# Spectral mix with two channel groups' weights on the diagonal of one 64x64 stationary

### What is the reference?

```python
M1 = 20; M2 = 20
def _spectral_conv(x, w):
    B, Cin, H, W = x.shape
    x_ft = jnp.fft.rfft2(x, norm='ortho')
    out = jnp.einsum('bixy,ioxy->boxy', x_ft[:, :, :M1, :M2], w.astype(x_ft.dtype))
    out_ft = jnp.zeros((B, w.shape[1], H, W // 2 + 1), dtype=x_ft.dtype)
    out_ft = out_ft.at[:, :, :M1, :M2].set(out)
    return jnp.fft.irfft2(out_ft, s=(H, W), norm='ortho')

for sw, cw, cb in ((sw0, cw0, cb0), (sw1, cw1, cb1), (sw2, cw2, cb2), (sw3, cw3, cb3)):
    x1 = _spectral_conv(x, sw)
    x2 = jnp.einsum('bchw,oc->bohw', x, cw) + cb[None, :, None, None]
    x = _gelu(x1 + x2)
```

### What does the change do?

In groups 1 to 7 a mode takes two matmuls in place of four. The stationary of one is 64x64: the 32x32 weights of two partition blocks stand on its diagonal, and the rest is zero, from a memset of the whole buffer at the start. The first group keeps four matmuls of 32x32, on slices of the same buffer. The zeros double the room that a weight takes, and the buffer keeps its size, so each of its two parts now holds ten modes of a chunk, half of it. Each half is loaded by four DMAs, one for a partition block, whose rows of 128 bytes are written 256 bytes apart. A part is loaded again as soon as its half has been used: the first half raises a semaphore of its own, the second the semaphore that ends the chunk. A fence and a wait for weights now stand ahead of each half.

```diff
+HM = MODES // 2
+SIDE_BY_SIDE = 2
-        SW = sb("SW", [128, 2, MODES, WID])
+        SW = sb("SW", [128, 2, HM, SIDE_BY_SIDE * WID])
...
-        def sp_chunk(e, l, c):
-            e.dma_start(SW[:, c % 2, :, :].rearrange("p m o -> p (m o)"), sw[bass.ds((l * CHUNKS + c) * 128, 128), :]).then_inc(sw_in[c % 2], 16)
+        def sp_half(e, l, n):
+            for a in range(Q4):
+                e.dma_start(SW[32 * a:32 * a + 32, n % 2, :, WID * (a % SIDE_BY_SIDE):WID * (a % SIDE_BY_SIDE) + WID],
+                            sw[bass.ds((l * CHUNKS + n // 2) * 128 + 32 * a, 32), HM * WID * (n % 2):HM * WID * (n % 2 + 1)].rearrange("i (m o) -> i m o", o=WID)).then_inc(sw_in[n % 2], 16)
...
-            sp_chunk(e, l, 0)
-            sp_chunk(e, l, 1)
+            sp_half(e, l, 0)
+            sp_half(e, l, 1)
...
-            for c in range(2, CHUNKS):
+            for c in range(1, CHUNKS):
                 yield c - 0.8
-
-                e.wait_ge(mm_full, CREDIT + mm_layer(g, l) + GB * F_T + c - 1)
-                sp_chunk(e, l, c)
+                e.wait_ge(sw_used, (g * LAYERS + l) * CHUNKS + c)
+                sp_half(e, l, 2 * c)
+                yield c - 0.4
+                e.wait_ge(mm_full, CREDIT + mm_layer(g, l) + GB * F_T + c)
+                sp_half(e, l, 2 * c + 1)
...
         def t_mix(e, g, l):
             mb = mm_layer(g, l) + GB * F_T
+            beside = 1 if isinstance(g, int) and g == 0 else SIDE_BY_SIDE
...
-                per_layer = (CHUNKS + 1 - c % 2) // 2
-                e.wait_ge(sw_in[c % 2], 16 * (per_layer * (g * LAYERS + l) + c // 2 + 1))
                 p = mm_slot(e, mb, c)
-                fence(e)
                 pv = p[:, 0:Q4 * GB * MODES * 2].rearrange("p (q m r) -> p q m r", q=Q4 * GB, r=2)
-                for k in range(MODES):
-                    for a in range(Q4):
-                        r = slice(32 * a, 32 * a + 32)
-                        m = e.matmul(pv[r, :, k, :], SW[r, c % 2, k, :], Sv[r, :, c * MODES + k, :], start=True, stop=True)
-                m.then_inc(mm_full, 1)
+                for half in range(2):
+                    e.wait_ge(sw_in[half], 16 * Q4 * (CHUNKS * (g * LAYERS + l) + c + 1))
+                    fence(e)
+                    for k in range(HM * half, HM * half + HM):
+                        for a in range(0, Q4, beside):
+                            r = slice(32 * a, 32 * a + 32 * beside)
+                            w = WID * (a % SIDE_BY_SIDE)
+                            m = e.matmul(pv[r, :, k, :], SW[r, half, k % HM, w:w + WID * beside], Sv[r, :, c * MODES + k, :], start=True, stop=True)
+                    m.then_inc(mm_full if half else sw_used, 1)
...
-                for t in (FW0, FW1, FW2, CONV, KB, ONES, RS, OHS, AREA4):
+                for t in (FW0, FW1, FW2, CONV, KB, ONES, RS, OHS, AREA4, SW):
                     e.memset(t[:], 1.0 if t is ONES else 0.0).then_inc(zeroed, 1)
```

More of the change, by code:

```diff
@@ L273, in early_fusion @@
         tokenizer_in, const_in, zeroed = sem("tokenizer_weights_in"), sem("mixer_weights_in"), sem("buffers_zeroed")
-        coords_in = sem("coords_in"); sw_in = [sem("sw_in0"), sem("sw_in1")]; conv_in = sem("conv_in")
+        sw_used = sem("sw_first_half_used"); coords_in = sem("coords_in"); sw_in = [sem("sw_in0"), sem("sw_in1")]; conv_in = sem("conv_in")
         tp_full = sem("turned"); tp_out = sem("turned_out"); mm_full = sem("multiplied_full"); mm_out = sem("multiplied_out")
@@ L579, in sp_setup @@
             e.sem_inc(row_out, 16)
-            e.wait_ge(zeroed, 9)
+            e.wait_ge(zeroed, 10)
             def load(d, s, **k):
@@ L1382, in before @@
                 e.sem_inc(mm_out, CREDIT); e.sem_inc(mm_full, CREDIT)
-                e.wait_ge(tokenizer_in, 16 * N_TOKENIZER); e.wait_ge(zeroed, 9)
+                e.wait_ge(tokenizer_in, 16 * N_TOKENIZER); e.wait_ge(zeroed, 10)
             def mixers(e):
-                e.wait_ge(const_in, 16 * NLOADS); e.wait_ge(zeroed, 10)
+                e.wait_ge(const_in, 16 * NLOADS); e.wait_ge(zeroed, 11)
             before(e)
```

### Where does the old version spend its time?

One profiled execution on the slowest core, in us unless ns is written; L12 is line 12 of the kernel. 1 busy time (PEld: TensorE's weight loads), 2 busy tenths in 40 slices (PEclk: granted clock), 3 DMA queues, 4 the chain that ended last, 5 costly groups with the idle time before them and its releaser, 6 DMA issues.

```text
span 12613.9 us, 153588 instructions
## 1 busy us (share of the span) xinstructions
PE 6531.4 (52%) x51536; PEld 4693.7 (37%) x51536; DVE 5012.7 (40%) x16213; ACT 3311.2 (26%) x9869; POOL 5926.6 (47%) x6157
## 2 busy tenths in 40 slices
PE   7747464556645566365654646546465554424103
PEld 6435343433434434243333433434343433313102
DVE  1343625345252533525345253352524435252512
ACT  2122222223222222222222222222222223222222
POOL 0054445445454444545455444444444445555563
PEclk7655655556555555555555555555555556555555
DMA  1011111111111111111111111111111111111111
GB/s 30 6 45 34 40 36 41 39 39 39 38 40 37 39 37 37 43 34 41 36 39 40 35 40 39 39 38 37 37 41 40 39 37 39 39 41 39 39 48 26
DMA packets 251313, 474.14 MB, mean 38 GB/s; under 512 B 130470, under 2 KB 130974, under 8 KB 250143
## 3 DMA queue, kind: packets, MB, share of 16 engines
q0 software_dynamic: 196608, 403.05, 12.1%
q1 hardware_dynamic: 53856, 60.52, 1.7%
HBM read 461.04 MB, written 2.10 MB: 37 GB/s over the span
## 4 chain that ended last, share of the span: by engine, by line
PE 27%; issue 26%; another core or an unknown queue 22%; DVE 16%; DVEq 5%; ACT 4%; DMA 0%; SPq 0%; ACTq 0%; POOL 0%; POOLq 0%
PE MM L430 4%; DVE KV L868 3%; PE PB L1126 2%; PE PB L1099 2%; ACT GATH L861 2%; PE PB L1164 2%; DVEq L843 2%; PE PB L1123 1%; PE PB L1140 1%; PE PB L1154 1%; PE MM L384 1%; DVE I L806 1%; DVE PF L844 1%; PE MM L407 1%
## 5 line engine op out<-in xcount | busy, mean ns | idle before, releaser
L637 POOL DMA_INDIRECT GATH<-in_table,IDX x6144 | 5923.0, 964 | 6556.4 <-DVE KV L868 4087.7
L861 ACT ACTIVATE GATH<-GATH,WT 128x128 f32<-128x128 f32 x6144 | 1905.2, 391 | 217.9 <-issue 217.3
L868 DVE TENSOR_REDUCE KV<-GATH 128x128 f32<-128x2048 f32 x384 | 1391.3, 3623 | 699.7 <-ACT GATH L861 424.9
L430 PE MATMUL MM<-SPEC,SW 32*32 32x8 f32 x25600 | 609.9, 196 | 1750.2 <-issue 1697.1
L430 PEld LDWEIGHTS MM<-SPEC,SW 32*32 32x32 f32 x25600 | 516.1, 148 | 1861.8 <-issue 1855.7
L539 DVE COPY TURN<-TP 80x512 f32<-80x512 f32 (+1 forms) x512 | 346.9, 684 | 978.4 <-remote 526.8
L498 ACT ACTIVATE SPEC<-MM 128x160 f32<-128x160 f32 x320 | 96.2, 301 | 2295.1 <-PE MM L430 1416.3
L384 PE MATMUL MM<-F,TURN 128*128 128x80 f32 x2048 | 429.4, 379 | 515.7 <-DVE TURN L539 440.6
L498 ACT ACTIVATE U<-MM 128x320 f32<-128x320 f32 (+1 forms) x416 | 219.8, 528 | 1801.5 <-remote 935.6
L384 PEld LDWEIGHTS MM<-F,TURN 128*128 128x128 f32 x2048 | 397.3, 288 | 582.8 <-issue 365.2
L469 PEld LDWEIGHTS MM<-G,TURN 80*128 80x128 f32 x2048 | 341.6, 240 | 542.4 <-DVE TURN L539 288.5
(11 more groups left out here) (201 smaller groups left out, 11252.9 us busy)
## 6 DMA issues: line engine op xcount, KB each, us to landing
GATH<-in_table,IDX POOLq DMA_INDIRECT x6144
SW<-in_sw SPq DMA_DIRECT2D x160, 320.0 KB
CONV<-in_cwb SPq DMA_DIRECT2D x128, 4.0 KB
CONV<-in_cwb SPq DMA_DIRECT2D x128, 0.1 KB
U<-in_xT SPq DMA_DIRECT2D x16, 96.0 KB
out<-OUTB SPq DMA_DIRECT2D x16, 96.0 KB
W1E<-in_w SPq DMA_DIRECT2D x1, 520.0 KB
W2E<-in_w SPq DMA_DIRECT2D x1, 512.0 KB
```

What stands on the lines that cost most here:

```text
L430: m = e.matmul(pv[r, :, k, :], SW[r, c % 2, k, :], Sv[r, :, c * MODES + k, :], start=True, stop=True)
L637: e.indirect_dma_start(GATH[:, r, k, :], None, table, bass.IndirectOffsetOnAxis(IDX[:, u // H, u % H, k:k + 1], 0)).then_inc(gath[r], 16)
L861: m = e.activation(GATH[:, r, k, :], GATH[:, r, k, :], ACT.Copy, scale=WT[:, u // H, u % H, k:k + 1])
L868: e.tensor_reduce(KV[:, u // H, u % H, :], GATH[:, u % RING, :, :].rearrange("p k d -> p d k"), AX.X, ALU.add).then_inc(S["gather_free"], 1)
```

### What were the times without the change?

| what | value |
|---|---|
| time, median of 3 runs | 12613.73 us (12612.83 to 12619.42) |
| the profiled execution | 12615.72 us, span 12613.9 us |
| TensorE matmul busy | 6531.4 us (52%), 51536 records |
| TensorE weight load busy | 4693.7 us (37%), 51536 records |
| VectorE busy | 5012.7 us (40%) |
| ScalarE busy | 3311.2 us (26%) |
| GpSimd busy (the gathers) | 5926.6 us (47%) |
| GpSimd's gather queue | 196608 packets, 403.05 MB, 12.1% of 16 DMA engines |

### Faster or slower?

The kernel now needs 0.58% more time.

| | before | after |
|---|---|---|
| time, median | 12616.03 us (8 runs, 12612.83 to 12624.4) | 12688.76 us (8 runs, 12672.08 to 12718.67) |
| ratio | | 1.0058, 95% interval 1.0047 to 1.0069 |

The changed kernel is 73 us slower. The forecast was a gain of 260 us. The profiled execution took 12697.34 us, span 12695.5 us.

The account below looks back on a forecast made before the run. The prediction took TensorE in the spectral mix to be bound by its instructions, not arithmetic. A gain of 520 us less 200 and 60 us of new waits gave -260 us: 12,350 us, within 11,950 to 12,700 us.

Parts of the forecast that it names:

- half of 1,040 us, 520 us: Spectral mix: 7.4 us a chunk, 1,040 us saved on TensorE; half counted as gain, since other waits lie close behind.
- The step that TensorE is bound by its instructions in the mix, so that half of them save half of the idle time: Spectral mix: TensorE waits only for issue; half the matmuls and weight loads should save 5.9 us of idle a chunk.
- 11.8 us a chunk: Mix outside the first group: 1,650 us of idle time lost over 140 chunks, taken as waiting for instruction issue.
- The step that half the records save about 1.5 of the 4 us busy a chunk: TensorE in the mix: half the matmuls and weight loads also cut about 1.5 of 4 us busy a chunk.
- The step that half of what TensorE saves reaches the end: Whole kernel: other waits lie close behind, so half of TensorE's 1,040 us was counted, -520 us.
- The step that the halves give back 260 us: Half chunks' weight loads: 1.4 us a chunk of new waits, 200 us, plus 60 us in the first group.
- The 64 ns a packet: Weight loads' DMA: assumed time of a 128-byte packet, so 80 packets a DMA engine take 5 us.
- The way to the other side: 410,000 small packets and 8 us of waiting a chunk would make 12,850 us: Small packets slow gathers and TensorE's instruction fetch, each chunk waits 8 us for weights: about 12,850 us; slower had chance 0.27.

### Why was the prediction wrong?

The main cause first. The change left TensorE's time in the mix where it was (2,360 us before, 2,330 and 2,390 us in two profiles after) and added 119 us of waits for weights. Two things ate the gain. The idle time in the mix comes from GpSimd's gathers far more than from the number of TensorE's instructions: with one of sixteen gathers and all the matmuls it fell from 1,750 to 188 us, with half the matmuls and all the gathers only to 1,482 us. And a 64x64 stationary runs at a quarter of the pace of a 32x32 one, 56 against 15 ns a record. With both the paired stationaries and whole chunks of weights the time was 0.9985 of before (0.9970 to 1.0001), nothing that can be told from no change; with the half chunks on top it was 1.0053 (1.0035 to 1.0070) and 1.0058 (1.0047 to 1.0069) in two sets of runs. The slowdown is the halves', some 85 us.

In the terms of the forecast: half of 1,040 us, 520 us, was to be gained. With every second mode left out, which halves the instructions at 32x32, the kernel gained 199 us; with the pairs and whole chunks 22 us, which is not told from nothing; with the halves on top it lost 73 us.

**The step that TensorE is bound by its instructions in the mix, so that half of them save half of the idle time.** This step failed. The idle time before the mix's matmuls was taken as a cost of each instruction, 11.8 us a chunk. With every second mode left out, all else as before, it went from 1,750 to 1,482 us, not to a half. With one of sixteen gathers and all the matmuls it went to 188 us. The timeline of before had it: a stretch of 40 us with one matmul record in 1.7 us begins and ends some 5 us after a burst of gathers does, and no block of TensorE's instructions is fetched in it. A wait of the kind "issue" has no releaser in the profile; that it belongs to the instructions was read into it.

**The step that half the records save about 1.5 of the 4 us busy a chunk.** The sign was wrong. In groups 1 to 7 the busy time rose from 562 to 767 us, 1.5 us a chunk more. Where nothing stalls, a record takes 15 ns at 32x32, with four partition blocks in turn, and 56 ns at 64x64, with two. The median weight load grew from 152 to 223 ns, and fewer of them overlap: 223 / 56, about four, in place of 152 / 15, about ten. The Trainium skill's page "TensorE: Matmul & The Clock Gate", in "The mechanism" of its part on packing small matmuls, states that a weight load overlaps matmuls in flight only when the row groups (here the partition blocks) differ; by that, two blocks in place of four leave less to overlap, and the 15 against 56 ns of the traces fit it. They fit another reading too: a 64x64 stationary has four times the elements, zeros included, and took about four times as long. No run has the one without the other. What the pace costs at the end is the distance between two runs with the same 14,400 records: every second mode left out, at 32x32, gave 0.9839, and the pairs, whole chunks, 0.9985. That is some 180 us (130 to 230 by the ends of their intervals) of the 199 us that halving could give, with the pairs' loads of four DMAs a chunk counted in it.

**The step that half of what TensorE saves reaches the end.** This held for half the modes and not beyond. With every second mode left out TensorE's time in the mix fell by 456 us (2,360 to 1,904 us, in two sets of runs) and the kernel's by 199 us, 44%. With two of twenty modes left in, it fell by 1,853 us and the kernel's by 482 us, 26%: much of the idle time moved to TensorE's other lines, so that the idle time of the kind "issue" over all lines fell by 677 us, while the mix's own fell by 1,396 us. So 520 us was too much to give for a half; nine tenths gave 482 us.

**The step that the halves give back 260 us.** The mechanism was right, the size too large. The half loads alone, with 32x32 matmuls, cost 142 us (1.0120, interval 1.0095 to 1.0146); on top of the slower pairs, which may cover part of the waits, about 85 us. The waits for weights measured 188 and 119 us, 1 us before. Two terms were mis-sized. The 64 ns a packet is the mean of a queue in which 20,480 packets of 2,560 bytes took 131 ns each; the trace of before has 4,108 packets of 128 bytes, which took 14 ns, and after the change they took 13 ns. And the first group paid 23 us (its first tokens are stored at 399.7 us against 376.8 us), not 60, though 48 of the 119 us of waits lie in it.

**The way to the other side: 410,000 small packets and 8 us of waiting a chunk would make 12,850 us.** The side was right, the reason not. GpSimd spent 965 ns on a gather as before (964), a chunk waited 119 / 160 = 0.75 us, and whole chunks loaded by the same 128-byte rows waited 22 us in all. So the number of packets is not what costs; the halves are, with half the cover and twice the loads to issue. The 12,850 us also come out only when 8 us for each of 160 chunks is set against all of the 1,040 us; the forecast itself counted half of them.

How the gathers hold TensorE back stays open. Their DMA traffic, their issue on GpSimd, and the recording of each instruction in the profile were not told apart.

### What carries over to other kernels?

Before counting an idle time against the instructions behind it, look at what the other engines and queues do in the same stretch: if the stall ends shortly after a burst of theirs and the instructions then come all at once, fewer instructions do little to shorten it, and what they save on one line can come back as idle time on others. Leaving half the work out is a cheap run that bounds such a change; here it gave 1.6%, and the slower large stationary used up nearly all of it. Doubling what a buffer's entry takes without doubling the buffer halves the time that covers its loads; here that cost some 85 us. Before taking a queue's mean time a packet for packets of another size, look for packets of that size: here the mean was 64 ns and theirs 14.

### What did the runs show of the hardware that was not expected?

- Gathers from GpSimd slowed TensorE's stream of instructions to about one in 0.8 us (23 matmuls and 23 weight loads in 39 us) without a fetch of its instructions being due, while VectorE's instructions in the same stretch followed each other within 0.15 us. The slow stretch began and ended some 5 us after the burst of gathers did. With fifteen of sixteen gathers taken away TensorE's idle time of the kind "issue" fell from 3,008 to 179 us, and the whole kernel, which waits for the gathers in other places too, went from 12477 to 7911 us.
- Eight columns of fp32 through a 32x32 stationary cost 15 ns a record with four partition blocks in turn, and 56 ns through a 64x64 one with two, at the same granted clock of 0.50.
- In three sets of runs, the last two of them on two different chips, the same kernel before took 12616, 12457 and 12477 us, a spread of 1.3%, while the ratio of the changed kernel to it was 1.0058 in the first and 1.0053 in the last.
